# A graph attention kernel whose gathered records no longer hold the own rows' mask

### What is the reference?

```python
def reference(x, adj, W0, b0, W1, a):                     # x 4096 x 128
    A = (adj == 1)                                        # layer 0: mean over neighbours
    x = layernorm(x + (A @ x) / A.sum(1) @ W0.T + b0)
    Wh = x @ W1                                           # layer 1: attention
    e = leaky_relu((Wh @ a1)[:, None] + (Wh @ a2)[None, :], 0.2)
    att = softmax(where(adj > 0, e, -9e15), axis=1)
    return layernorm(x + elu(att @ Wh))
```

### What does the change do?

The own rows' mask leaves the gathered records (`REC` shrinks from 4736 to 4224 words). ScalarE now runs all four blocks of a group (three of the last listed one) and writes bytes that are not zero where there is an edge, in place of a result that nothing read. VectorE packs the four blocks of a group into one bit each (`pack`), 128 words a row; SyncE stores each packed group to a DRAM scratch. GpSimd fetches 512 bytes for each node of a chunk (`gather_edges`), in rounds 2 to 10, and VectorE turns them into the mask just ahead of `scores` (`chunk_mask`). The last group's pack stands between the finished index and round 0, and `edge_places` (five small operations) in round 1.

```diff
-REC = OWN + F + N
+REC = F + N
+EDGE = 32768.0
+EDGE_BIT = 3
+WORDS = OWN // 4
+ONE_EACH = 0x01010101
+def edges_of(r):
+    return {2: [0, 1], 3: [2, 3], 4: [4], 6: [5], 7: [6], 8: [7, 8], 9: [9, 10], 10: [11]}.get(r, [])
...
 # SyncE, load
-                        sp.wait_ge(reach_ready, (i - IN_SLOTS + 1) * ACT_REACH)
-                        sp.wait_ge(reach_end_ready, i - IN_SLOTS + 1)
+                        sp.wait_ge(reach_ready, (i - IN_SLOTS + 1) * NB)
...
+                for i, q in enumerate(OWN_ORDER[:-1]):
+                    sp.wait_ge(packed_ready, i + 1)
+                    sp.dma_start(edge_bits[q * P:(q + 1) * P, :], packed[:, i]).then_inc(edges_stored, 16)
 # GpSimd
+            def gather_edges(k):
+                if k == 0:
+                    pool.wait_ge(edges_stored, 16 * (NQ - 1))
+                    pool.wait_ge(edge_index_ready, 1)
+                if k >= LEAST:
+                    pool.wait_ge(mask_ready, k - LEAST + 1)
+                column = place(k)
+                where = bass.IndirectOffsetOnAxis(ap=edge_index[:, column:column + 1], axis=0)
+                pool.indirect_dma_start(edge_rows[:, k % LEAST], None, edge_bits[:, :], where, bounds_check=N // NB - 1,
+                                        oob_is_err=False).then_inc(edges_landed[k % LEAST], 16)
...
+                for c in edges_of(r):          # at the end of round r, behind gather(r + AHEAD)
+                    gather_edges(c)
 # ScalarE, find_reached
-                if i > 0:
-                    act.wait_ge(reach_ready, i * ACT_REACH)
-                for b in range(ACT_REACH):
-                    nc.scalar.activation(junk[:, b], own_in[:, i % IN_SLOTS, b], ACT.Relu,
+                if i >= 2:
+                    act.wait_ge(packed_ready, i - 1)
+                for b in range(ACT_REACH if i == NQ - 2 else NB):
+                    nc.scalar.activation(edges[:, i % 2, b].bitcast(F8), own_in[:, i % IN_SLOTS, b], ACT.Relu, scale=EDGE, saturate=False,
                                          accum_out=reach[:, (q - 1) * NB + b:(q - 1) * NB + b + 1]).then_inc(reach_ready, 1)
+                if i == NQ - 2:
+                    nc.scalar.activation(edges[:, i % 2, ACT_REACH].bitcast(F8), own_in[:, i % IN_SLOTS, ACT_REACH], ACT.Relu,
+                                         scale=EDGE, saturate=False).then_inc(reach_ready, 1)
 # VectorE
+            def pack(i):
+                words = edge_words[:, i % 2]
+                dve.wait_ge(reach_ready, (i + 1) * NB)
+                for b in range(NB):
+                    picked = ONE_EACH << (EDGE_BIT + b)
+                    if b == 0:
+                        nc.vector.tensor_scalar(packed[:, i], words[:, 0], picked, None, ALU.bitwise_and).then_inc(packed_part, 1)
+                    else:
+                        dve.wait_ge(packed_part, i * (NB - 1) + b)
+                        nc.vector.scalar_tensor_tensor(packed[:, i], words[:, b], picked, packed[:, i], ALU.bitwise_and,
+                                                       ALU.bitwise_or).then_inc(
+                            packed_part if b < NB - 1 else packed_ready, 1)
+            def edge_places():
...
+            def chunk_mask(k):
+                column = place(k)
+                if k == 0:
+                    dve.wait_ge(valid_step, 5)
+                dve.wait_ge(edges_landed[k % LEAST], 16 * (k // LEAST + 1))
+                nc.vector.tensor_scalar(mask_words[:, OT + k], edge_rows[:, k % LEAST], edge_bit[:, column:column + 1],
+                                        valid_words[:, column:column + 1], ALU.logical_shift_right,
+                                        ALU.bitwise_and).then_inc(mask_ready, 1)
...
                 for i in range(2):             # own_part
-                    find_reached(i)
                     own_binary(i)
...
                     for q in (2 * i, 2 * i + 1):
                         low_part(q)
+                    pack(i)
                 place_nodes(0, early_tiles, EARLY)
                 for i in range(2, NQ - 1):
-                    find_reached(i)
+                    if i == NQ - 2:
+                        find_reached(i)
                     own_binary(i)
                     if i + 2 < NQ:
                         low_part(i + 2)
                     if i == EARLY_GROUPS:
                         index_nodes(0, EARLY)
+                    if i < NQ - 2:
+                        pack(i)
                 flag_nodes(1, NK)
                 own_binary(NQ - 1)
                 place_nodes(1, NK, NK)
                 index_nodes(1, NK)
+                pack(NQ - 2)
...
 # VectorE, binary(k)
-                nc.vector.tensor_scalar(mask[:, OT + k], rec_in(k)[:, 0:OWN], 0.0, valid[:, column:column + 1],
-                                        ALU.is_gt, ALU.mult, saturate=False).then_inc(mask_ready, 1)
 # scores(c)
+                if c >= OT:
+                    chunk_mask(c - OT)
 # round_of
+                if r == 1:
+                    edge_places()
 # host
-            rec_first=np.concatenate([own_cols, xc.view(np.int32), ac[:, 0:HALF]], axis=1),
+            rec_first=np.concatenate([xc.view(np.int32), ac[:, 0:HALF]], axis=1),
```

More of the change, by code:

```diff
@@ L127, in sem @@
             return ctx.enter_context(nc.semaphore(name))
+        edge_bits = nc.dram_tensor("edge_bits", (N // NB, WORDS), I32, kind="Internal").ap()
         arena = sb("arena", [P, max((REC_SLOTS - EARLY) * REC, IN_SLOTS * NB * OWN + N)], I32)
@@ L154, in build @@
         a01t_tiles = a01t.rearrange("p s w -> p (s w)").bitcast(F8).rearrange("p (s q i b) -> p s q i b", s=2, q=NQ, b=NB)
-        mask = sb("mask", [P, NT, OWN], F8)
+        mask = sb("mask", [P, NT, OWN], I8)
+        mask_words = mask.rearrange("p t i -> p (t i)").bitcast(I32).rearrange("p (t w) -> p t w", w=WORDS)
+        edges = a01[:, 1].rearrange("p (s b i) -> p s b i", s=2, b=NB)
+        edge_words = a01[:, 1].bitcast(I32).rearrange("p (s b w) -> p s b w", s=2, b=NB)
+        edge_rows = sb("edge_rows", [P, LEAST, WORDS], I32)
+        edge_index = sb("edge_index", [P, NK], U32)
+        edge_bit = sb("edge_bit", [P, NK], I32)
+        valid_byte = sb("valid_byte", [P, NK], I32)
+        valid_half = sb("valid_half", [P, NK], I32)
+        valid_words = sb("valid_words", [P, NK], I32)
         whs = sb("whs", [P, NT, HW], F32)
+        packed = whs[:, OT + LEAST:OT + LEAST + NQ - 1, 0:WORDS].bitcast(I32)
         f2 = sb("f2", [P, NT], F32)
@@ L194, in build @@
         f1_diag = x_own_sb
-        junk = a01[:, 0, 0:NB * OWN].rearrange("p (b i) -> p b i", b=NB)
         mark = sb("mark", [P, 1], F32)
@@ L223, in build @@
         end_index = sb("end_index", [P, 2], U32)
-        valid = sb("valid", [P, NK], F32)
         beyond = sb("beyond", [P, NK], F32)
@@ L265, in build @@
         end_landed = sem("end_landed")
+        edges_landed = [sem(f"edges_landed{i}") for i in range(LEAST)]
+        packed_part, packed_ready, edges_stored, edge_index_ready, valid_step = (
+            sem("packed_part"), sem("packed_ready"), sem("edges_stored"), sem("edge_index_ready"), sem("valid_step"))
         filled, consts, ones_ready, norm_consts = sem("filled"), sem("consts"), sem("ones_ready"), sem("norm_consts")
@@ L444, in gather @@
                     pool.wait_ge(binned, pieces_before(k - REC_SLOTS + 1))
-                    pool.wait_ge(mask_ready, k - REC_SLOTS + 1)
                     pool.wait_ge(xb_ready, k - REC_SLOTS + 1)
@@ L462, in gather @@
                         rest_landed[s], 16)
+                if k >= LEAST:
+                    gather_edges(k)
+            def gather_edges(k):
+                if k == 0:
+                    pool.wait_ge(edges_stored, 16 * (NQ - 1))
+                    pool.wait_ge(edge_index_ready, 1)
+                if k >= LEAST:
+                    pool.wait_ge(mask_ready, k - LEAST + 1)
[3 more added lines that the diff above has]
+                                        oob_is_err=False).then_inc(edges_landed[k % LEAST], 16)
             def chain(c):
@@ L501, in round_of @@
                         pool.wait_ge(y_ready, OT + r - 1)
-                    nc.gpsimd.tensor_tensor(xb[:, r % 2], rec_in(r)[:, OWN:OWN + F].bitcast(F32), b_rows[:],
+                    nc.gpsimd.tensor_tensor(xb[:, r % 2], rec_in(r)[:, 0:F].bitcast(F32), b_rows[:],
                                             ALU.add).then_inc(xb_ready, 1)
@@ new lines, in edge_places @@
+            def edge_places():
+                nc.vector.tensor_scalar(edge_index[:], index[:], 2, None, ALU.logical_shift_right).then_inc(edge_index_ready, 1)
+                nc.vector.tensor_scalar(edge_bit[:], index[:].bitcast(I32), NB - 1, None, ALU.bitwise_and).then_inc(valid_step, 1)
+                nc.vector.tensor_scalar(valid_byte[:], slot_no[:], count_f[:], 257.0, ALU.is_lt, ALU.mult).then_inc(valid_step, 1)
+                dve.wait_ge(valid_step, 2)
```

(15 more changed lines are left out.)

### What does the profiler show before the change?

The page is one execution under the profiler, slowest core; times in us unless marked ns, Lnnn a source line. Parts: engine busy times, 40 slices in busy tenths (PEclk is TensorE's granted clock), DMA queues, the critical chain, the costliest instruction groups (busy, mean ns, idle before and its releaser), DMA issues. The chain is left out here.

```text
span 147.2 us, 2728 instructions; the slowest of 8 cores (143.5 to 147.2 us)
## 1 busy us (share of the span) xinstructions
PE 114.1 (77%) x905; PEld 98.8 (67%) x905; DVE 115.2 (78%) x293; ACT 67.9 (46%) x185; POOL 64.3 (44%) x69
## 2 busy tenths in 40 slices
PE   0094259979879289995999699999999997799700
PEld 0093158978657267664777689899998996679600
DVE  0597785799969799978907999897959997467892
ACT  3000484796855030664258255645256452663511
POOL 0300000302830579868660988868885075021011
PEclk9999555999999658999599999999999999999975
DMA  4799989999999999999999989999999994000002
GB/s 75 235 312 309 292 175 323 335 361 341 350 319 348 353 304 331 334 309 334 326 318 324 312 240 306 333 310 328 324 342 339 347 331 165 0 4 2 0 0 71
DMA packets 6213, 38.50 MB, mean 261 GB/s; under 512 B 912, under 2 KB 1552, under 8 KB 2448
## 3 DMA queue, kind: packets, MB, share of 16 engines
q0 software_dynamic: 3600, 26.98, 55.1%
q1 hardware_dynamic: 2160, 10.82, 22.6%
q10 hardware_dynamic: 432, 0.46, 1.7%
HBM read 40.11 MB, written 0.26 MB: 274 GB/s over the span
## 5 line engine op out<-in xcount | busy, mean ns | idle before, releaser
L811 PE MATMUL ps<-xparts,a01t 128*128 128x257 f16 x384 | 51.7, 285 | 0.7 <-ACT a01t L604 0.3
L811 PEld LDWEIGHTS ps<-xparts,a01t 128*128 128x128 fp8e5 x384 | 38.9, 102 | 7.6 <-issue 0.6
L470 POOL TENSOR_TENSOR rstd<-vare,minus_half 128x1 f32<-128x1 f32 x16 | 19.0, 1237 | 26.2 <-DVE vare L1148 26.2
L604 ACT ACTIVATE a01t<-ps 128x512 f32<-128x512 f32 x22 | 13.0, 598 | 27.9 <-PE ps L803 27.6
L550 ACT ACTIVATE a<-arena 128x512 int8<-128x512 int32 x21 | 13.0, 619 | 17.8 <-DMA arena<-own_t 17.8
L706 PE MATMUL ps<-w0t_sb,arena 128*128 128x128 f32 x64 | 12.1, 366 | 11.0 <-DMA arena<-xt 7.1
L706 PEld LDWEIGHTS ps<-w0t_sb,arena 128*128 128x128 f32 x64 | 11.3, 274 | 11.4 <-issue 7.1
L803 PE MATMUL ps<-ident,a 128*128 128x128 f32 x96 | 15.5, 288 | 4.3 <-DVE a L1173 3.8
L717 PE MATMUL ps<-xparts,own 128*128 128x257 f16 x128 | 16.2, 283 | 0.2
L803 PEld LDWEIGHTS ps<-ident,a 128*128 128x128 f32 x96 | 11.6, 147 | 5.6 <-DVE a L1173 4.2
L717 PEld LDWEIGHTS ps<-xparts,own 128*128 128x128 fp8e5 x128 | 12.8, 101 | 2.9 <-DVE own L1021 0.7
(11 more groups left out here) (142 smaller groups left out, 200.3 us busy)
## 6 DMA issues: line engine op xcount, KB each, us to landing
arena<-own_t SPq DMA_DIRECT2D x8, 1024.0 KB, 16.5
arena<-xt SPq DMA_DIRECT2D x4, 512.0 KB, 6.8
x_own_sb<-x_own ACTq DMA_DIRECT2D x1, 256.0 KB, 15.2
w_all_sb<-w_all SPq DMA_DIRECT2D x1, 129.0 KB, 8.8
out<-arena SPq DMA_DIRECT2D x1, 128.0 KB, 1.8
out<-arena ACTq DMA_DIRECT2D x1, 128.0 KB, 2.0
arena<-rec_first,index POOLq DMA_INDIRECT x6, 12.6
arena<-rec_rest,index POOLq DMA_INDIRECT x6, 13.4
```

The lines of the kernel that those rows point to most:

```text
L470: nc.gpsimd.tensor_tensor(rstd[:, at:at + 1], vare[:, at:at + 1], minus_half[:, 0:1], ALU.pow).then_inc(rstd_ready, 1)
L604: nc.scalar.activation(a01t[:, k % 2, half * N // 8:(half + 1) * N // 8].bitcast(F32), ps[:, 2 + half, :], ACT.Copy).then_inc(copied, 1)
L811: mm = nc.tensor.matmul(ps[:, 4 + k % 2, 0:XW], a01t_tiles[:, k % 2, q, :, b], xparts[:, q * NB + b, :], start=(q == 0 and b == 0), stop=( ...
```

### How long did it take before?

| what | value |
|---|---|
| median of three runs | 150.58 us (148.90 to 150.69) |
| the profiled execution | 149.02 us, span 147.2 us on its slowest core |
| busy, share of the span | DVE 78%, PE 77%, ACT 46%, POOL 44% |
| bytes read | 38.50 MB in DMA packets, 26.98 MB of them on the gathers' queue |
| GpSimd's issue of a record's first piece | 1704 ns mean, into `arena` |

### Did it help?

Slower: a run takes 8.0% more time than it did.

The changed kernel takes 161.15 us (median of 10 runs, 160.74 to 163.47) beside 149.41 us for the kernel before on the same chip: 1.080 of its time (95% interval 1.075 to 1.085). It is slower by 11.7 us. The profiled execution took 161.16 us, its slowest core 159.4 us.

What follows compares the result with a forecast made beforehand. It took the neighbour list, then twelve rounds feeding TensorE, as the bound: 150.6 + 3 (late round 0) - 1 (masks) + 1 (`edge_places`, GpSimd) - 1 (slack), about 152.6 us, with 8 chances in 10 for 148.8 to 155.8 us.

Steps and rivals of the forecast that it cites:

- The step that failed: On GpSimd in the rounds: one more issue, 1.0 to 1.7 us, overfills rounds with a record's gather; VectorE waits 0 to 1 us.
- The packs ahead of the list: VectorE before round 0: packs of 1.4 us, net 0.7 a group; flags 3 us later, index 2, round 0 about 3.
- slack in rounds 2 and 3: In the early rounds after the late start: slack there takes 1 us back from the forecast time.
- The wait for the last group: VectorE ahead of the list: its existing 0.96 us wait absorbs part of the packs and takes one us back.
- the forecast's 3 - 1 us: Start of the rounds: 3 us added for the late round 0, less 1 us for slack in rounds 2 and 3.
- The bytes: Record gathers: 3.1 MB less, some 9 us of transfer at 337 GB/s, mostly buy slack, as no round waits for a record.
- The sum: Whole kernel: 150.6 + 3 - 1 + 1 - 1 gives about 152.6 us.
- Masks and GpSimd's load: Rounds: mask 0.48 to about 0.3 us, perhaps 1 us gained, taken back by `edge_places`; GpSimd's extra issues cost 0 to 1 us.
- The other side: Rounds: records land earlier or rounds start without TensorE's idle and low clock, packs hidden: 147.0 us; faster by over 2%: 0.14.

### Why was the prediction wrong?

**The main cause.** The new fetches of the own rows' edges, one of 64 KB for each chunk of 128 nodes, sit on the queue that carries the records, and in each round they were issued behind the record's pieces. Chunk 5's rows were issued at 108.83 us and landed at 118.4, and VectorE waited 8.9 us for them on the slowest core; all waits of this kind came to 8.8 to 10.1 us on each of the eight cores. With all twelve fetches kept but not waited for, the kernel took 153.2 us in place of 161.15 (1.025 of the kernel before); with five of them asked for one or two rounds earlier 153.6 us (1.027); with only two of them issued ahead of the record of their round 153.7 us (1.017 of the kernel before, against 1.080). Moving only the first of the two, chunk 5's, did nothing (161.7 us), since VectorE then waited 7.65 us for chunk 6's rows.

**The step that failed** is the one on GpSimd: "one more issue, at 1.0 to 1.7 us, overfills a round that has a record's gather too, and VectorE waits for its norms: 0 to 1 us in all". It priced the fetch by the time of its issue and left out the time to landing. In its place stood a wait of about 8 us. The rows of the kernel before held this price. These are from its timelines, GpSimd's and then VectorE's:

```profile
102.48 1.31 POOL L461 DMA_INDIRECT early_rec<-rec_rest,index  x1 [0.30 <-issue]
...
108.76 0.76 DVE L1225 SCALAR_TENSOR_TENSOR weights<-weights,e2s,mask 128x512 f32<-128x512 f32 x1 [1.51 <-ACT weights L621]
```

The first is the last piece of chunk 10's record, in GpSimd's round 6; the diff puts chunk 5's fetch right behind it, at 103.8 us. The second is the operation of round 8 that reads chunk 5's mask, 5 us later. The DMA issues of 100 to 104 us, with their us to landing, have that piece:

```profile
early_rec<-rec_rest,index POOLq DMA_INDIRECT x1, 16.2
```

It landed at 118.7 us (102.48 + 16.2), and a fetch that lands no sooner than the piece ahead of it comes 9.9 us after its read at 108.76. Even by the medians that the page of the kernel before gives for pieces into `arena`, 12.6 and 13.4 us, the wait is an estimated 6.3 to 7.1 us. In the changed kernel the rows landed at 118.4 us and the wait was 8.9 us; nothing of it is seen in busy times.

The Trainium skill, "DMA: Bandwidth & Descriptors", section "SWDGE vs HWDGE vs iDMA", says that only one context is allocated for DMAs whose descriptors GpSimd makes. The traces agree: each late fetch landed 0.2 to 0.3 us behind the record piece issued before it, and chunks 5 and 6 had their rows earlier in the same round once the fetch was issued ahead of that round's pieces.

**The packs ahead of the list.** Forecast: flags 3 us later, index 2 us, round 0 3 us, of which slack in rounds 2 and 3 takes 1 us back. Between the slowest cores of the two kernels the flags came 2.9 us later (40.69 to 43.56), the index 3.4 (48.12 to 51.52), round 0 4.4; by the medians of all cores they came 3.3, 3.2 and 4.3 us later. A pack took 1.1 us, not 1.4. The wait for the last group did give 1 us back where there was one (that group's copy started at 42.29 before and at 44.11 after, 1.8 us later), but only three of the eight cores of the kernel before had it, of 0.96 to 1.30 us. What the forecast did not have is a wait for TensorE ahead of the index. In the kernel before it is short:

```profile
48.12 0.18 DVE L1083 SCALAR_TENSOR_TENSOR index<-ps,beyond 128x23 uint32<-128x23 f32 x1 [0.43 <-PE ps L739]
```

In the changed kernel it is 2.2 us on four of the eight cores, the slowest among them. There the own groups' last 32 products took 5.38 us, at a mean granted clock of 0.83 from 40 to 50 us; on the other four they took 3.74 us at 1.00, and the wait was 0.57 us. With the packs, ScalarE's fourth block and the stores alone the wait stayed at 0.43 us on every core; what made the difference is not isolated. Rounds 0 to 3 gave about half of the delay back: 4.4 us at the start of round 0 were 2.1 us at the start of round 4. With the packs, the fourth block and the stores alone the kernel before took 1.016 of its time, 2.4 us more, near the forecast's 3 - 1 us.

**The bytes.** That the 3.1 MB which leave the gathers would mostly buy slack held: with the records shortened alone, and the mask made at the same cost from words that they still hold, the kernel before took 0.993 of its time, 1 us of the 9 us that the transfer is worth. The sum had no term for this 1 us. The slack is thin in one place: in the kernel before, chunk 10's last piece landed at 118.7 us and was read at 119.1.

**Masks and GpSimd's load.** The new mask operation took 0.34 us typically where 0.48 was, and the small operations of round 1 (`edge_places`, six of them and not five) 0.8 us together, both near the forecast. With nobody waiting for a fetch the changed kernel stands at 1.025; the packs are 1.6% and the short records give 0.7% back, so some 1.5%, about 2 us, is left for the fetches' load on GpSimd and on the queue and for all the rest. That is a difference of three ratios with intervals of 0.4 to 0.7% each way, and no run isolates it. So the 11.7 us are about 8 for the wait, 2.4 for the packs, 2 for this rest, less 1 for the bytes.

**The other side.** The gain that records landing earlier, or rounds starting sooner, were to bring (147.0 us) was not seen: of the kernels with packs and fetches the best median was 153.2 us.

### What carries over to other kernels?

On a loaded queue a new fetch costs its issue time plus everything that is already queued ahead of it, and what matters is the time at which its data is read. Write down issue, landing and need for each new fetch before its bytes are counted. Take the landing from the piece that will stand ahead of it: that piece's issue plus its time to landing, in the same stretch of the trace and not by the median of the page (here 16.2 us against 12.6). A fetch of few bytes that is needed soon goes ahead of the large ones of its round (another queue was not tried); GpSimd's idle time says nothing about when data lands. When a late wait is removed, look at the next user of the same kind, which may have been hidden by the first.

### What did the runs show of the hardware?

A fetch of 64 KB took 2.5 us from issue to landing (median of three) when the queue was empty, after 128 us in the changed kernel. On the loaded queue the same bytes took 9.6 us (chunk 5's rows in the changed kernel), 7.3 us (the same rows issued ahead of their round's record) and 11.4 us (chunk 6's rows in that kernel), where the record pieces just ahead took 11.1 to 12.4 us. Its time to landing followed what was ahead of it and not its own bytes. The Trainium skill, "DMA: Bandwidth & Descriptors", section "Anatomy of one DMA — SWDGE (gpsimd) path", gives 2.0 us and the bytes at 436 GB/s; by that page 64 KB is an estimate of 2.2 us, near the 2.5 us of the empty queue.

In the stretch from 110 to 120 us, which holds the wait, PE was busy for 6.59 us at a granted clock of 1.00; in the next 10 us the clock was 0.66 in the mean, between the levels of 1.2 and 2.4 GHz. The products that turn a chunk's rows took 428 ns each there, against 272 ns from 100 to 110 us, so the wait of 8.9 us was followed by slower products too.
